# Latent attention of a four-layer kernel: other PSUM banks, earlier masks, and pair 1's moves before unit 4's exponential

## The diff under test

Pair 0's keys go to bank 4 instead of 0 and its values to bank 7 instead of 1, so banks 0 to 3 are free of them; the second transpose of pair 1 goes to bank 4 instead of 7. Pair 0's masks are written before its transposes, behind waits for the copies of layer 2's last unit, and no longer wait for the moved keys and values. Pair 1's transposes wait for pair 0's moved keys (they share bank 4), and so do pair 0's scores. On ScalarE, pair 1's keys and values are moved before unit 4's exponential and not after it.

```diff
--- before.py
+++ after.py
@@ -970,11 +970,11 @@
         t_ps = [shaped(m.psum[:, n * BANK:(n + 2) * BANK], (P, CHUNKS, P)) for n in (0, 2, 0, 2, 0, 0, 0, 4)]
         pair_c = [m.psum[:, n * BANK:(n + 2) * BANK].rearrange("p (b n) -> p b n", b=2)[:, :, 0:D].rearrange("p b (s c t) -> p b s c t", s=2, c=2) for n in (4, 6, 2, 6)]
         c_ps, sum_ps = ([pair_c[n // 2][:, n % 2, s, :, :] for n in range(2 * NB)] for s in range(2))
-        o_ps, f3_ps = [banks[n][:, 0:D] for n in (4, 6, 2, 4)], [[banks[n + k][:, D:D + P] for k in range(KT)] for n in (4, 6)]
+        o_ps, f3_ps = [banks[n][:, 0:D] for n in (4, 6, 2, 4)], [[banks[n][:, D:D + P] for n in at] for at in ((4, 5), (6, 4))]
 
         f_ps, q2_ps = [banks[n][:, 0:TOK] for n in (4, 5)], [banks[n][:, D:D + P] for n in (6, 7, 4, 5)]
-        q_ps, k_ps = ([shaped(banks[n][:, 0:D], (P, 2, P)) for n in at] for at in ((5, 7), (0, 4)))
-        v_ps, r_ps = [banks[n][:, 0:D] for n in (1, 5)], [[banks[n][:, 0:P] for n in at] for at in ((3, 2), (5, 4))]
+        q_ps, k_ps = ([shaped(banks[n][:, 0:D], (P, 2, P)) for n in at] for at in ((5, 7), (4, 4)))
+        v_ps, r_ps = [banks[n][:, 0:D] for n in (7, 5)], [[banks[n][:, 0:P] for n in at] for at in ((3, 2), (5, 4))]
         hid_ps, result_ps = banks[TILES:2 * TILES], [banks[p][:, 0:D] for p in range(PAIRS)]
 
         one_made, f_psum, f_act, f_dve, q_psum, q_act, q_dve = m.sem_list("one_made f_psum f_act f_dve q_psum q_act q_dve")
@@ -1134,6 +1134,8 @@
 
                 def turn_latents(p):
                     pe.wait_ge(ln_done, p + 1)
+                    if p:
+                        pe.wait_ge(k3_moved, 1)
                     for k in range(KT):
                         mm = pe.transpose(f3_ps[p][k], ln_out[:, p, k * P:(k + 1) * P], G.ident[:, :])
                     mm.then_inc(f3_psum, 1)
@@ -1153,16 +1155,20 @@
                 def open_latent(p):
 
                     for i in (2, 3, 0, 1):
+                        if not p:
+                            pe.wait_ge(pt_act, NB)
+                            pe.wait_ge(pt_dve, copies_by_dve(NB - 1))
                         if p and i == 3:
                             pe.wait_ge(q3_ready, 2 * PAIRS)
-                        if i == 0:
+                        if p and i == 0:
                             pe.wait_ge(k3_moved, p + 1)
-                        if i == 1:
+                        if p and i == 1:
                             pe.wait_ge(v3_moved, p + 1)
                         pe.matmul(s_ps[PAIRS + p][:, i, :, :], G.pick[:, :, :].rearrange("p c t -> p (c t)"),
                                   G.closed[:, 2 * p:2 * p + 2, :, :].rearrange("p b s t -> p b (s t)").unsqueeze(2).to_broadcast([P, 2, 2, P]), start=True, stop=False)
 
                 def latent_scores(p):
+                    pe.wait_ge(k3_moved, p + 1)
                     for b in range(2):
                         pe.wait_ge(q3_ready, 2 * p + b + 1)
                         for c in range(2):
@@ -1256,11 +1262,11 @@
                 grouped_context(2)
                 grouped_outputs(0)
                 grouped_context(3)
+                open_latent(0)
                 turn_latents(0)
                 grouped_outputs(1)
                 latent_projections(0)
                 turn_latents(1)
-                open_latent(0)
                 latent_scores(0)
                 latent_projections(1)
                 open_latent(1)
@@ -1330,8 +1336,8 @@
                 move_latents(0)
                 move_projections(0)
                 move_latents(1)
+                move_projections(1)
                 exponent(4)
-                move_projections(1)
                 exponent(5)
                 move_turned(4)
                 exponent(6)
```

## The computation

```python
def _L3_xattn_ref(x, latents, attention_mask, ...):   # x: the context, latents: layer 2's output
    h = jnp.concatenate([x, latents], axis=1)
    q = (latents @ q_w + q_b).reshape(b, k_len, NH, DH)
    kv = (h @ kv_w + kv_b).reshape(b, p + k_len, NH, DH, 2)
    kmat, v = (kv[..., 0], kv[..., 1])
    attn = jnp.einsum('bkhd,bnhd->bhkn', q, kmat) / DH
    full_mask = jnp.concatenate([attention_mask.astype(bool), jnp.ones((b, k_len), bool)], axis=-1)
    attn = jnp.where(full_mask[:, None, None, :], attn, -jnp.inf)
    attn = jax.nn.softmax(attn.astype(jnp.float32), axis=-1)
    attn_out = jnp.einsum('bhkn,bnhd->bkhd', attn, v).reshape(b, k_len, H)
    attn_out = attn_out @ out_w + out_b + residual       # residual = latents
    out = rmsnorm(attn_out, postnorm_w)
    out = jax.nn.gelu(out @ mlp_w1 + mlp_b1) @ mlp_w2 + mlp_b2
    return out + residual
```

## Where the time went without the edit

| | before |
|---|---|
| median of the runs | 268.11 us (267.79 to 281.7) |
| the profiled execution | 269.63 us |
| its span, slowest core (7) | 268.0 us |
| spans of the 8 cores | 262.9 to 268.0 us |
| mean granted TensorE clock, core 7 | 0.955 |
| busy: PE, DVE, ACT, POOL | 82%, 63%, 49%, 34% |

### Profiler output for the unedited kernel

One profiled execution on the slowest core, in us unless ns is written; L12 is line 12 of the kernel. 1 busy time (PEld: TensorE's weight loads), 2 busy tenths in 40 slices (PEclk: granted clock), 3 DMA queues, 4 the chain that ended last, 5 costly groups with the idle time before them and its releaser, 6 DMA issues. The chain is left out here.

```text
span 268.0 us, 5132 instructions; the slowest of 8 cores (262.9 to 268.0 us)
## 1 busy us (share of the span) xinstructions
PE 218.7 (82%) x2060; PEld 192.9 (72%) x2060; DVE 168.1 (63%) x308; ACT 130.9 (49%) x241; POOL 91.5 (34%) x72
## 2 busy tenths in 40 slices
PE   0297779598999999799899479999885879777595
PEld 0286748497999999589797479869764766555495
DVE  1629949826589868822768985525268676875261
ACT  2264734646757464716583217478457113640450
POOL 3160515642507035923340803523180059000100
PEclk9999999999999999979999959999999799998599
DMA  5950794429948424371324201300000000000001
GB/s 141 314 190 2 238 300 171 158 86 307 274 144 326 175 69 150 115 218 31 128 82 157 78 2 39 119 2 0 0 4 0 2 4 0 2 2 4 0 0 39
DMA packets 9598, 27.28 MB, mean 102 GB/s; under 512 B 1667, under 2 KB 2917, under 8 KB 9318
## 3 DMA queue, kind: packets, MB, share of 16 engines
q1 hardware_dynamic: 9142, 26.34, 30.2%
q10 hardware_dynamic: 432, 0.61, 0.9%
HBM read 26.67 MB, written 0.28 MB: 101 GB/s over the span
## 5 line engine op out<-in xcount | busy, mean ns | idle before, releaser
L306 POOL TENSOR_TENSOR g_w_lo<-g_w_raw,g_w_hi 128x1024 fp32r<-128x1024 f32 x24 | 60.3, 2518 | 91.9 <-ACT g_w_hi L588 91.9
L588 ACT ACTIVATE g_w_hi<-g_w_raw 128x1024 fp32r<-128x1024 f32 x40 | 41.6, 1058 | 5.4 <-DMA g_w_raw<-in_stream 5.3
L395 PE MATMUL psum<-g_w_hi,first_ot_hi 128*128 128x256 f32 x80 | 24.0, 299 | 5.2 <-DVE first_ot_lo L855 5.2
L743 DVE TENSOR_TENSOR g_w_lo<-g_w_raw,g_w_hi 128x1024 fp32r<-128x1024 f32 x12 | 18.2, 1520 | 14.3 <-ACT g_w_hi L588 14.2
L395 PE MATMUL psum<-g_w_hi,first_ot_lo 128*128 128x256 f32 x80 | 23.0, 288 | 0.0
L395 PE MATMUL psum<-g_w_lo,first_ot_hi 128*128 128x256 f32 x80 | 23.0, 288 | 0.0
L610 ACT ACTIVATE first_q_sb<-psum,g_cols 128x256 f32<-128x256 f32 x32 | 12.9, 470 | 14.2 <-PE psum L365 14.2
L395 PEld LDWEIGHTS psum<-g_w_hi,first_ot_hi 128*128 128x128 f32 x80 | 15.6, 195 | 5.4 <-issue 5.3
L855 DVE SCALAR_TENSOR_TENSOR first_ot_lo<-psum,g_cols,first_ot_hi 128x256 fp32r<-128x256 f32 x32 | 13.4, 477 | 8.2 <-ACT first_ot_hi L701 8.2
L378 PE MATMUL psum<-g_w_hi,first_ctx_hi 128*128 128x512 f32 x32 | 13.3, 416 | 5.7 <-DVE g_values_place L824 4.8
L365 PE MATMUL psum<-first_feat_hi,g_w_hi 128*128 128x256 f32 x80 | 17.3, 299 | 0.5 <-ACT first_act_raw L620 0.5
(11 more groups left out here) (220 smaller groups left out, 561.7 us busy)
## 6 DMA issues: line engine op xcount, KB each, us to landing
g_w_raw<-in_stream SPq DMA_DIRECT2D x40, 512.0 KB, 5.8
first_v_spread<-v_rows SPq DMA_DIRECT2D x2, 1024.0 KB, 6.7
g_wq<-in_wq SPq DMA_DIRECT2D x2, 256.0 KB
g_wo<-in_wo SPq DMA_DIRECT2D x2, 256.0 KB
first_ctx_tok<-in_ctx_tok ACTq DMA_DIRECT2D x1, 256.0 KB, 4.8
g_x_res<-in_x_tok SPq DMA_DIRECT2D x1, 256.0 KB, 4.7
first_w<-in_w ACTq DMA_DIRECT2D x1, 256.0 KB, 7.1
g_ctx_f<-in_ctx_f SPq DMA_DIRECT2D x1, 256.0 KB, 6.9
```

Of the source, the lines that this page charges most:

```text
L306: pool.tensor_tensor(lo, G.w_raw[:, n % RAW_RING, :], hi.bitcast(F32), ALU.subtract).then_inc(G.low_by_pool, 1)
L395: mm = pe.matmul(o_ps[:, p, :], x, w, start=False, stop=final)
L588: act.activation(halves(n)[0], G.w_raw[:, n % RAW_RING, :], ACT.Copy).then_inc(G.w_high, 1)
L743: dve.tensor_tensor(lo, G.w_raw[:, n % RAW_RING, :], hi.bitcast(F32), ALU.subtract).then_inc(G.low_by_vector, 1)
```

## Timing with the edit

Run time went down by 0.9%.

The kernel after took 266.47 us (median of 10 runs, 265.16 to 267.52); the kernel before, run beside it, 269.17 us (median of 10, 267.79 to 281.7). The ratio of the two is 0.991, with a 95% interval of 0.9881 to 0.9938, that is 1.7 to 3.2 us less. A core is disturbed now and then by a lower clock; such runs are left out of the ratio.

A forecast was written before the change was run, and what follows sets the result against it. A chain of waits through TensorE, VectorE and ScalarE was taken to bound the kernel there; 0.96 + 0.70 = 1.66 us, of which 1.3 kept, gave 268.0 - 1.3 = 266.7 us, range 265.1 to 268.3.

The forecast's parts named there:

- The masks leave the chain, 0.96 us: Pair 0's masks, moved ahead of its transposes into TensorE's 1.61 us idle time, let unit 4's reduction start 0.96 us earlier.
- The new wait for pair 0's moved keys costs nothing: Second transposes' wait for moved keys ends with the old one: keys moved at 221.3 us, normalized rows come at 221.4.
- The exponential behind the moves is free, and VectorE has no gap: Moving pair 1's keys and values first delays nothing: unit 4's transposes wait anyway; VectorE loses 0.70 us idle before unit 6.
- Only 1.3 us of the gain reaches the end: Unit 4's copy, context and unit 5's transposes gain only about 1.2, so 1.3 of unit 6's 1.66 us is kept.
- The clock as a way to a slower time: Low clock arriving at the same moment covers 2 us more of the final matmuls at half speed, giving 268.7 us.

## Looking back

### Why the prediction was right, and where it was short

The prediction was 266.7 us in a range of 265.1 to 268.3, from a gain of 1.3 us; 266.47 us was measured. That the two are so close is partly luck. The prediction started from 268.0 us, and the kernel before took 269.17 beside the kernel after; its gain of 1.3 lies below the measured 1.7 to 3.2. A start that was too low and a gain that was too small offset each other. The mechanism held but for one step, the fourth below. The main cause of the gain is that VectorE's list of reductions and subtractions in the latent softmax, which sets the pace there, begins 0.96 us earlier and no longer has the pause of 0.70 us in its middle: in the trace "the stretch", from pair 0's normalized latents to the last normalization of a context, fell from 28.17 to 26.42 us on every core.

- **The masks leave the chain, 0.96 us: right.** They had stood between the transposes and the scores of pair 0. Now they run from 215.83 us, while TensorE waits for the layer norm. With ScalarE's order put back and the masks early the stretch was 27.21 us, 0.96 under 28.17, of which the other banks made 0.03.
- **The new wait for pair 0's moved keys costs nothing: right.** The transposes of pair 1's normalized rows now wait for them too. The keys were moved at 220.80 + 0.63 = 221.43 us, the normalized rows were there at 221.13 + 0.41 = 221.54, and the transposes started at 221.60. There is only 0.1 us between the two, so a slower move would have shown. That wait is there since the keys and the transposes now share a bank. The Trainium skill, "PSUM — Partial Sum Buffer", section "PSUM bank collisions raise a hardware error", has two engines on one bank and quadrant at once as an error, at different addresses too; no run here lets them meet.
- **The exponential behind the moves is free, and VectorE has no gap: right, 0.70 us forecast, 0.79 measured.** The moves of pair 1's keys and values, put ahead of that exponential, were to bring pair 1's scores in time for unit 6's reduction. Unit 4's exponential started at 226.81 us, right after the moves; its transposes had to wait for unit 5's subtraction, until 229.10, in any case. Pair 1's scores ended at 228.84, before VectorE asked for them at 229.03. With the masks late and only ScalarE's order new the stretch was 27.35 us, 0.79 under the 28.14 of the other banks alone; put onto the early masks the order brought 27.21 - 26.42, again 0.79. The further 0.09 lies mostly in how queued instructions follow each other: unit 6's reduction starts at 229.03 us and unit 5's subtraction ends at 229.10, where before the reduction came 0.71 after that end (230.61 against 228.68 + 1.22).
- **Only 1.3 us of the gain reaches the end: this term was mis-sized, and with it the path; 1.75 arrived.** The prediction had unit 6's reduction 0.96 + 0.70 = 1.66 us earlier, then followed unit 4's copy, its context and unit 5's transposes, and let their gain, 1.2 us by its estimate, pull the end down to 1.3. Measured from the normalized latents, unit 5's transposes came 1.45 us earlier (233.71 - 216.89 before, 232.42 - 217.05 after), so the 1.2 was low too; but they weren't what the next step waited for. VectorE's copy of them stands behind unit 7's subtraction in its list: the transposes ended at 233.51 us and the copy began at 233.81, and before at 234.80 and 235.40. The slack shrank from 0.60 to 0.30 us and the copy gained all of VectorE's 1.75. A run in which unit 4's row sums were written three times, which put those transposes 0.90 us later, moved the copy by only 0.64 and the stretch by 0.65 to 0.75, which shows the slack. By the Trainium skill, "PSUM — Partial Sum Buffer", section "Engine vs sequencer instructions", the queues of ScalarE and VectorE are strictly first in, first out; the trace agrees, with a copy whose input lay ready for 0.30 us.
- **The other banks** alone, with both orders put back, left the stretch at 28.14 us and the time at 1.0021 of before (0.9985 to 1.0057). So 1.75 is 0.03 for the banks, 0.93 for the masks and 0.79 for the order.
- **The clock as a way to a slower time didn't come.** The prediction's rival had the low clock arrive at the same moment and so cover 2 us more of the final matmuls. Where it set in at once, it came with the work: in windows of 0.5 us, core 7 before was at 0.50 (1.2 GHz) from 245.5 to 255.5 us, with the last normalization of a context at 245.06, and core 2 after at 0.50 to 0.52 from 240.5 to 250.5, with that normalization at 240.07. The stretch's 1.75 us lies within the measured 1.7 to 3.2, and near its lower end; whether there is more than the stretch is not settled. From the last normalization of a context to the last low half of the MLP's first operands took 4.83 to 6.04 us on the cores before (mean 5.53) and 4.84 to 6.04 after (mean 5.43), depending on whether the low clock had already set in. The slowest core before took 6.03 there and the slowest after 4.85; to the last VectorE instruction they took 20.59 and 19.10. So 1.49 of the 3.07 us between these two executions (269.63 and 266.56 us) lies behind the stretch, where the granted clock differs (0.53 and 1.00 up to those low halves): it is the luck of these two cores. Four cores after had the long form (5.95 to 6.04), as had four before, so it isn't shown to be a fruit of the change. No experiment moved the clock by itself.

### What to carry to other kernels

When a step is taken out of a relay between engines, follow the engine that has the most work in the stretch through its own list, and count its idle time: VectorE's fell from 1.68 to 0.72 us before unit 4's reduction and from 0.70 to none before unit 6's, 1.66 of the 1.75 us gained here. A path through another engine that gains less only uses up slack. Before crediting a shorter or longer path with the end, compare when its result is ready with when the reader gets to it. A fixed stretch between two named instructions, read on all cores, resolves a few hundredths of a microsecond where the whole time resolves about one.

### What the runs showed of the hardware that was not expected

Queued VectorE instructions overlap a little: the reduction that follows a 128x1024 subtraction starts 0.07 us before the subtraction's end (229.03 against 227.88 + 1.22), so an idle gap that closes gives back more than its length (0.70 us of idle time, 0.79 gained). The copy behind unit 7's subtraction starts 0.08 us before that one's end (233.81 against 232.66 + 1.23).

The granted clock around the end of the latent attention isn't the same on all cores of one execution. The windows of the kernel after, core 1 and then core 3 (from:to us, length, busy time and instructions of TensorE, its weight loads, VectorE, ScalarE and GpSimd, then the clock):

```profile
243.50:249.00 5.50, 1.81 (x9) 1.18 (x9) 2.30 (x7) 2.09 (x7) 0.74 (x2) 0.99 0.01 3
...
249.00:256.00 7.00, 7.00 (x46) 7.00 (x47) 2.33 (x5) 3.37 (x7) 0.00 (x0) 0.76 0.00 0
```

```profile
243.50:249.00 5.50, 2.46 (x9) 1.54 (x8) 1.91 (x6) 2.94 (x7) 0.74 (x2) 0.50 0.01 3
249.00:256.00 7.00, 7.00 (x49) 7.00 (x48) 2.90 (x6) 2.68 (x7) 0.00 (x0) 0.77 0.00 0
```

Core 1 had 0.99 (2.4 GHz nearly throughout) while TensorE was mostly idle; core 3 was at 0.50 (1.2 GHz) there. In the next 7 us, in the MLP, they had nearly the same, 0.76 and 0.77. TensorE was busy 1.81 us of the 5.5 on core 1 and 2.46 on core 3, with nine matmul records on both. From the last normalization of a context to the last VectorE instruction, cores 0, 1, 4 and 5 of this execution, which had the high clock in the first part, took 18.92 to 19.13 us, and the other four 20.59 to 20.62. So the clock set cores about 1.5 us apart, nearly what this change brought. It isn't always so much: with the early masks and ScalarE's order of before, three cores with 0.98 or 0.99 in the first part took 20.28 or 20.29 us, as they had 0.52 or 0.53 in the next 7 us, four with the low clock at once 20.57 to 20.62, and the eighth 19.68.
